# The routed experts' sums: started from gathered rows of x and bias and scattered to the output, instead of turned back by matrix products

## The edit

The output is no longer brought back into order on TensorE. SyncE stores x to a DRAM tensor `x_rows`. 16 small matmuls with two columns each give, for every sorted place, its token's number and its expert; VectorE casts them to int32. GpSimd issues for each sorted tile an indirect gather of x's rows into `ys` and one of the bias rows into `bias_s`, eight in all, and then adds the two. The steps add to these sums. After the last step of a tile GpSimd issues an indirect scatter of its rows to `out`. The transposes of `perm` and of the one-hot matrix, the cuts of `ys`, the matmuls of L1665 and L1670, the addition of x and SyncE's stores of the output are gone. The diff, without the declarations:

```diff
@@ -411,7 +406,6 @@
             load_item(WO + 2, 0)
             sp.wait_ge(masked, 8 * G)
             sp.wait_ge(pv_done, 2 * G)
-            sp.dma_start(bias_f, bias_in).then_inc(bias_loaded, 16)
             sp.dma_start(sort_c, sort_in).then_inc(sort_loaded, 16)
             load_item(WO + 3, 1)
             with sp.Fori(9, ITEMS // 2) as m:
@@ -419,9 +413,8 @@
                 load_item(2 * m + 1, 1)
 
             for t in range(T):
-                sp.wait_ge(result, t + 1)
-                sp.dma_start(out[t * P:(t + 1) * P, :], x_res[:, t, :]).then_inc(out_stored, 16)
-            sp.wait_ge(out_stored, 16 * T)
+                sp.wait_ge(xn_ready, 2 * T + t + 1)
+                sp.dma_start(x_rows[t * P:(t + 1) * P, :], x_res[:, t, :]).then_inc(x_stored, 16)
 
 
         @block.gpsimd
@@ -503,8 +496,24 @@
                 nc.gpsimd.tensor_tensor(xn_lo[:, t, :], xn[:, t, :], xn_hi[:, t, :], ALU.subtract).then_inc(
                     xn_lo_cut, 1)
             pool.wait_ge(o_out, T)
-            pool.wait_ge(perm_ready, T)
-            nc.gpsimd.memset(ys, 0.0).then_inc(ys_zero, 1)
+            pool.wait_ge(x_stored, 16 * T)
+            pool.wait_ge(index_ready, 2)
+            for i in range(T):
+                nc.gpsimd.indirect_dma_start(ys[:, i * D:(i + 1) * D], None, x_rows,
+                                             bass.IndirectOffsetOnAxis(row_of[:, i:i + 1], 0)).then_inc(x_sorted[i], 16)
+                nc.gpsimd.indirect_dma_start(bias_s[:, i * D:(i + 1) * D], None, bias_in,
+                                             bass.IndirectOffsetOnAxis(expert_of[:, i:i + 1], 0)).then_inc(
+                                                 bias_sorted[i], 16)
+            for i in range(T):
+                rows = slice(i * D, (i + 1) * D)
+                pool.wait_ge(x_sorted[i], 16)
+                pool.wait_ge(bias_sorted[i], 16)
+                nc.gpsimd.tensor_tensor(ys[:, rows], ys[:, rows], bias_s[:, rows], ALU.add).then_inc(ys_ready, 1)
+            for i in range(T):
+                pool.wait_ge(e_added, EXPERTS + i)
+                nc.gpsimd.indirect_dma_start(out, bass.IndirectOffsetOnAxis(row_of[:, i:i + 1], 0),
+                                             ys[:, i * D:(i + 1) * D], None).then_inc(out_stored, 16)
+            pool.wait_ge(out_stored, 16 * T)
 
 
         @block.scalar
@@ -790,14 +799,6 @@
             for c in range(C):
                 act.wait_ge(sort_hi, c + 1)
                 nc.scalar.activation(xs_hi[:, c, :], bank[4 + c][:], ACT.Copy).then_inc(xs_hi_ready, 1)
-            for t in range(T):
-                act.wait_ge(perm_turned, t + 1)
-                nc.scalar.activation(permT[:, t, :], bank[4 + t][:].bitcast(F16)[:, 0:512], ACT.Copy).then_inc(
-                    permT_ready, 1)
-
-            for t in range(T):
-                act.wait_ge(e_added, EXPERTS + t)
-                nc.scalar.activation(ys_hi[:, t, :], ys[:, t * D:(t + 1) * D], ACT.Copy).then_inc(ys_hi_cut, 1)
 
 
         @block.vector
@@ -1205,12 +1206,8 @@
             then(nc.vector.scalar_tensor_tensor(gate_lo[:], small[:, 24:56], W_SCALE, gate_hi[:], ALU.mult,
                                                 ALU.subtract))
 
-            dve.wait_ge(bias_loaded, 16)
-            then(nc.vector.tensor_scalar(bias_hl[0], bias_f[:], 1.0, None, ALU.mult))
-            nc.vector.tensor_tensor(bias_hl[1], bias_f[:], bias_hl[0], ALU.subtract)
             dve.wait_ge(sort_loaded, 16)
             nc.vector.tensor_copy(before, sort_c[:, SC_BEFORE:SC_BEFORE + P])
-            nc.vector.tensor_copy(ident_h, ident[:])
             residual(3, o_out, bank[0:4], 1.0 / (W_SCALE * O_SCALE))
 
 
@@ -1242,12 +1239,15 @@
             then(nc.vector.tensor_tensor(cand[:], onehot[:], counts, ALU.mult))
             nc.vector.tensor_copy(starts, bank[1][:, T * EXPERTS:T * EXPERTS + EXPERTS + 1])
             then(nc.vector.tensor_reduce(place, cand[:], AX.X, ALU.add))
+            nc.vector.tensor_copy(names[:, :, 0], sort_c[:, SC_PLACE:SC_PLACE + T])
+            nc.vector.tensor_copy(names[:, :, 1], first[:]).then_inc(named, 1)
             for t in range(T):
                 nc.vector.tensor_scalar(perm[:, t, :], iota, place[:, t:t + 1], None, ALU.is_equal).then_inc(
                     perm_ready, 1)
-            dve.wait_ge(choice_turned, 1)
-            nc.vector.tensor_copy(oneT, bank[2][0:EXPERTS, :].rearrange("e (t n) -> e t n", t=T)).then_inc(
-                choice_T, 1)
+            dve.wait_ge(indexed, 1)
+            of = bank[3][:, 0:2 * T].rearrange("p (t k) -> p t k", t=T)
+            nc.vector.tensor_copy(row_of, of[:, :, 0]).then_inc(index_ready, 1)
+            nc.vector.tensor_copy(expert_of, of[:, :, 1]).then_inc(index_ready, 1)
 
 
             ends = starts[:, 1:EXPERTS]
@@ -1284,26 +1284,15 @@
                 nc.vector.tensor_copy(xs_lo[:, c, :], bank[c][:]).then_inc(xs_lo_ready, 1)
 
 
-            def ys_lo_part(t):
-                dve.wait_ge(ys_hi_cut, t + 1)
-                nc.vector.tensor_tensor(ys_lo[:, t, :], ys[:, t * D:(t + 1) * D], ys_hi[:, t, :],
-                                        ALU.subtract).then_inc(ys_lo_cut, 1)
-
-            dve.wait_ge(ys_zero, 1)
             dve.wait_ge(steps_ready, 1)
             for n in range(STEPS):
                 e = step_expert(n, mybir.EngineType.DVE)
                 rows = ys[:, bass.ds((n - e) * D, D)]
+                dve.wait_ge(ys_ready, min(n + 1, T))
                 dve.wait_ge(e_unit, n + 1)
                 wait(dve, e_added, n)
                 nc.vector.scalar_tensor_tensor(rows, bank[n % 4][:], step_mask[:, n:n + 1], rows, ALU.mult,
                                                ALU.add).then_inc(e_added, 1)
-                if n >= EXPERTS:
-                    ys_lo_part(n - EXPERTS)
-            ys_lo_part(T - 1)
-            for t in range(T):
-                dve.wait_ge(moe_out, t + 1)
-                nc.vector.tensor_tensor(x_res[:, t, :], bank[4 + t][:], x_res[:, t, :], ALU.add).then_inc(result, 1)
 
 
         @block.tensor
@@ -1622,16 +1611,13 @@
                 mm = nc.tensor.matmul(bank[1][:, T * EXPERTS:T * EXPERTS + EXPERTS + 1], ones_b[:], below[:, t, :],
                                       start=(t == 0), stop=(t == T - 1), skip_group_check=True)
             mm.then_inc(counted, 1)
-            for t in range(T):
-                mm = nc.tensor.transpose(bank[2][0:EXPERTS, t * P:(t + 1) * P], onehot[:, t, :], ident[:])
-            mm.then_inc(choice_turned, 1)
 
 
             for part, done, where in ((xn_hi, sort_hi, 4), (xn_lo, sort_lo, 0)):
                 for c in range(C):
                     if part is xn_lo and c == 0:
                         pe.wait_ge(xn_lo_cut, T)
-                        pe.wait_ge(choice_T, 1)
+                        pe.wait_ge(index_ready, 2)
                     for t in range(T):
                         if part is xn_hi and c == 0:
                             pe.wait_ge(xn_hi_cut, t + 1)
@@ -1639,12 +1625,15 @@
                         mm = nc.tensor.matmul(bank[where + c][:], part[:, t, c * P:(c + 1) * P], perm[:, t, :],
                                               start=(t == 0), stop=(t == T - 1))
                     mm.then_inc(done, 1)
-            for t in range(T):
-                pe.wait_ge(xs_hi_ready, t + 1)
-                for i in range(T):
-                    mm = nc.tensor.transpose(bank[4 + t][:].bitcast(F16)[:, i * P:(i + 1) * P],
-                                             perm[:, t, i * P:(i + 1) * P], ident_h)
-                mm.then_inc(perm_turned, 1)
+                    if part is xn_hi and c == 0:
+                        pe.wait_ge(named, 1)
+                        for i in range(T):
+                            for t in range(T):
+                                mm = nc.tensor.matmul(bank[3][:, 2 * i:2 * i + 2], perm[:, t, i * P:(i + 1) * P],
+                                                      names[:, t, :], start=(t == 0), stop=(t == T - 1),
+                                                      skip_group_check=True)
+                        mm.then_inc(indexed, 1)
+            pe.wait_ge(xs_hi_ready, T)
 
 
             pe.wait_ge(steps_ready, 1)
@@ -1657,28 +1646,6 @@
                                         (we_hi[:, bass.ds(e * ITEM + c * 512, 512)],
                                          we_lo[:, bass.ds(e * ITEM + c * 512, 512)])) for c in range(C)]
                       ).then_inc(e_unit, 1)
-
-
-            pe.wait_ge(permT_ready, T)
-            for t in range(T):
-                for hl in range(2):
-                    nc.tensor.matmul(bank[4 + t][:], oneT[:, t, :], bias_hl[hl], start=(hl == 0), stop=False,
-                                     skip_group_check=True)
-            def back(t, i):
-                for part in (ys_hi, ys_lo):
-                    last = i == T - 1 and part is ys_lo
```

(36 more changed lines are left out.)

## The program it belongs to

```python
def _L1_ffn_ref(x, gate_w, gate_b, expert_w, expert_b):
    xf = x.reshape(-1, x.shape[-1])
    gate_logits = xf @ gate_w.T + gate_b
    gates = jax.nn.softmax(gate_logits, axis=-1)
    selected = jnp.argmax(gates, axis=-1)
    out = jnp.zeros((xf.shape[0], expert_w.shape[1]), dtype=xf.dtype)
    for j in range(expert_w.shape[0]):
        yj = xf @ expert_w[j].T + expert_b[j]
        out = out + jnp.where((selected == j)[:, None], yj, 0.0)
    return out.reshape(*orig_shape[:-1], expert_w.shape[1])
...
x = x + _L1_ffn_ref(_layernorm(x, axis=-1), L1_ffn_gate_w, L1_ffn_gate_b, L1_ffn_expert_w, L1_ffn_expert_b)
```

## Baseline

| what | value |
|---|---|
| time, median of 3 runs (lowest to highest) | 639.45 us (639.31 to 639.61) |
| the profiled execution: time, span | 638.16 us, 636.4 us |
| TensorE busy over the span | 94% |
| 586.0 to 589.0 us (sort begins): TensorE busy, granted clock | 2.80 us, 0.50 |
| 589.0 to 595.7 us (sort): TensorE busy, granted clock | 6.70 us, 0.97 |
| 595.7 to 624.3 us (expert steps): TensorE, VectorE, GpSimd busy; clock | 28.60, 8.71, 0.00 us; 1.00 |
| 624.3 to 636.4 us (end): TensorE, VectorE, GpSimd busy; clock | 8.87, 4.81, 0.00 us; 1.00 |
| GpSimd addition, 128x512 float32 (L454, earlier stage), mean | 1287 ns |
| last low part of `xn` on GpSimd (L503): start, duration | 584.13 us, 1.15 us |

### Profiler output for the unedited kernel

The page is one execution under the profiler, slowest core; times in us unless marked ns, Lnnn a source line. Parts: engine busy times, 40 slices in busy tenths (PEclk is TensorE's granted clock), DMA queues, the critical chain, the costliest instruction groups (busy, mean ns, idle before and its releaser), DMA issues.

```text
span 636.4 us, 11432 instructions
## 1 busy us (share of the span) xinstructions
PE 601.3 (94%) x3021; PEld 286.0 (45%) x3022; DVE 454.5 (71%) x1083; ACT 409.5 (64%) x1115; POOL 260.8 (41%) x203
## 2 busy tenths in 40 slices
PE   8999999999998999997899999999998999996997
PEld 7445444444443444442444444444444444444443
DVE  5898876566677778786888888888887636377434
ACT  4878245555552777778999999999995534343201
POOL 0490014444400355557877777777774000003000
PEclk9999999999999999999999999999999999998999
DMA  8921104244420397877999989889899664510001
GB/s 260 420 88 67 66 1 161 93 176 179 168 67 0 63 234 172 227 165 137 192 182 181 169 167 174 168 169 171 170 170 209 224 252 165 230 67 1 1 2 66
DMA packets 179604, 93.43 MB, mean 147 GB/s; under 512 B 170345, under 2 KB 170473, under 8 KB 175729
## 3 DMA queue, kind: packets, MB, share of 16 engines
q1 hardware_dynamic: 178992, 91.97, 57.3%
q10 hardware_dynamic: 576, 1.05, 0.4%
HBM read 50.00 MB, written 1.05 MB: 80 GB/s over the span
## 4 chain that ended last, share of the span: by engine, by line
POOL 27%; issue 26%; PE 25%; DVE 13%; ACT 4%; DMA 3%; POOLq 1%; ACTq 0%; SPq 0%; DVEq 0%
PE bank L1316 21%; POOL arena L489 21%; POOL arena L479 5%; DMA arena<-in_stream 2%; PE bank L1639 1%; PE bank L1670 1%; DVE ln_st L820 1%; ACT bank L538 1%; DVE arena L816 1%; DVE arena L1010 1%; DMA arena<-in_ffn_scale 1%; DVE arena L968 1%; DVE arena L848 1%; DVE arena L1002 1%; DVE arena L856 1%
## 5 line engine op out<-in xcount | busy, mean ns | idle before, releaser
L1316 PE MATMUL bank<-arena 128*128 128x512 f16 (+1 forms) x2448 | 545.0, 379 | 22.3 <-DVE arena L1142 12.7
L1316 PEld LDWEIGHTS bank<-arena 128*128 128x128 f16 (+1 forms) x2448 | 235.2, 98 | 310.3 <-issue 32.0
L489 POOL TENSOR_TENSOR arena<-arena 128x512 f16<-128x512 f32 x128 | 148.2, 1158 | 46.3 <-ACT arena L735 45.4
L740 ACT ACTIVATE arena<-arena,lift 128x512 f32<-128x512 f32 x128 | 91.8, 717 | 14.2 <-DVE lift L1164 10.0
L816 DVE SCALAR_TENSOR_TENSOR arena<-arena 128x512 f16<-128x512 f32 (+1 forms) x104 | 72.4, 749 | 34.7 <-ACT arena L518 34.7
L1161 DVE CUSTOM_DVE_ANT_0 arena<-bank,arena 128x512 f32<-128x512 f32 x128 | 87.6, 685 | 4.8 <-POOL arena L489 4.5
L518 ACT ACTIVATE arena<-arena 128x512 f16<-128x512 f32 (+1 forms) x104 | 57.7, 615 | 40.3 <-PE bank L1316 33.8
L735 ACT ACTIVATE arena<-arena 128x512 f16<-128x512 f32 x128 | 78.5, 614 | 0.0
L479 POOL TENSOR_TENSOR arena<-arena 128x512 f16<-128x512 f32 x32 | 44.7, 1395 | 68.6 <-DVE arena L1080 68.6
L538 ACT ACTIVATE bank<-bank 128x128 f32<-128x128 f32 x192 | 50.5, 263 | 25.2 <-PE bank L1316 21.7
L503 POOL TENSOR_TENSOR arena<-arena 128x512 f16<-128x512 f32 x4 | 4.6, 1158 | 93.9 <-ACT arena L777 88.9
(11 more groups left out here) (150 smaller groups left out, 481.5 us busy)
## 6 DMA issues: line engine op xcount, KB each, us to landing
arena<-in_stream SPq DMA_DIRECT2D x28, 1024.0 KB, 5.0
arena<-in_ffn_scale SPq DMA_DIRECT2D x11, 768.0 KB, 4.8
arena<-in_ffn_int SPq DMA_DIRECT2D x11, 512.0 KB, 3.3
arena<-arena SPq DMA_TRANSPOSE x160, 3.3
arena<-in_nat SPq DMA_DIRECT2D x2, 1024.0 KB, 10.1
arena<-in_stream SPq DMA_DIRECT2D x4, 256.0 KB, 5.8
arena<-in_stream ACTq DMA_DIRECT2D x4, 256.0 KB, 5.9
arena<-in_x SPq DMA_DIRECT2D x1, 1024.0 KB, 8.6
```

The costliest lines, as they stand in the source:

```text
L489: nc.gpsimd.tensor_tensor(p_nat[u][:, S2:2 * S2], xn[:, (u + 2) % 4, :], p_nat[u][:, 0:S2], ALU.subtract).then_inc(p_lo, 1)
L740: nc.scalar.activation(xn[:, (u + 2) % 4, :], xn[:, (u + 2) % 4, :], ACT.Exp, bias=lift[:, u % 4:u % 4 + 1], scale=-1.0, accum_out=psum_p[ ...
L1316: mm = nc.tensor.matmul(out_ap, w, m, start=start and n == 0, stop=stop and n == 3 * len(pairs) - 1, skip_group_check=True)
```

## Expected

TensorE was taken to bound the experts' steps, with a tail behind them. Last addition near 625.9, scatter landed at 629.4, 6.5 before 635.9: 639.45 - 6.5 = 633.0 us, 8 times in 10 between 630.8 and 638.5.

## On the chip

The edit saved 0.98% of the run time.

The changed kernel takes 633.15 us (median of 5 runs, 631.68 to 635.22) against 639.45 us: a ratio of 0.9902, 95% interval 0.9878 to 0.9926, so 1% faster. Its profiled execution took 633.45 us with a span of 631.6 us; that of the kernel before took 638.16 us with 636.4 us. The spans differ by 4.8 us, the medians by 6.3 us. Spans are given to 0.1 us, and so are the sums made with them.

The account below looks back on a forecast made before the run.

Parts of the forecast that it names:

- the chain behind the last addition into the sums: After the last addition at 625.12: 32 products back, addition of x, a store; result complete at 635.9; the change removes it.
- The scatter behind the last addition: At the kernel's end: one indirect scatter, 1.5 us assumed for GpSimd's issue plus 2.0 for landing, landing at 629.4.
- The work ahead of the steps: Before the experts' steps: two small copies and 16 two-column products add 0.8 us; the removed transposes hardly help.
- The gathers: Between indices and sums: eight issues at up to 1.8 us each must not hold TensorE, which needs no addition until 606.8.
- The slower side: Gather issues at 3.5 us each: first sum at 620.3, steps stall 13.5, time about 648.5 us; chance of slower 0.11.

## Looking back

### Why the prediction was right, and which of its terms were not

The forecast of 633.0 us met 633.15, and the main cause is the one it named: the chain behind the last addition into the sums. Before, 32 products, the addition of x and a store came after it, and 11.3 us passed from that addition to the end of the span; with one scatter it is 4.4 us. With the products back put in again and the gathers kept, the kernel took 638.69 us, against 639.27 for the kernel before on the same chip. That run also splits the 6.9 us: 4.9 us for the products back, the copy and the store against the scatter, and 2.0 us for the eight bias products, which had stood on the path for 1.8 to 1.9 us between the last step and the products back.

- **The scatter behind the last addition: right, nearly by size.** The forecast had 1.5 us for its issue, an assumption, and 2.0 us for its landing, 3.5 us in all. It started 0.28 us after the addition and landed 2.7 us after its start, 3.0 us in all; the issue itself (0.97 us) lies within the 2.7. Not in the sum was what follows a landing: 1.4 us to the end of the span, against 0.4 us before. GpSimd closes its program with a DRAIN, which took 1.06 us there; in the kernel before SyncE's came last, and it took 0.01 us. With plain stores in place of the scatters, which leave the rows in sorted order, it was 0.4 us again, the end cost 2.5 us in place of 4.4, and the time was 631.58 us. So the tail as a whole shrank by 6.9 us where the forecast had 7.3, by two errors that partly cancel. The Trainium skill (DMA: Bandwidth & Descriptors, Anatomy of one DMA — SWDGE (gpsimd) path) fits a transfer issued by GpSimd with 2.0 us plus bytes / 436e3, which gives 2.6 us for 256 KB as an estimate. The scatter's 2.7 us agrees; the gathers' 3.5 to 4.1 us, also for 256 KB, do not. The Trainium skill (Perfetto Trace Analysis, DMA Instruction — SWDGE (GPSIMD)) says that the end of such an instruction in a profile is the end of its making descriptors, the orders for the DMA engines, and not the end of the data's movement. This trace agrees in that the instruction ends after 0.97 us and the data land 2.7 us after its start.
- **The work ahead of the steps: the term that was mis-sized.** The forecast counted 0.8 us for two small copies on VectorE and 16 two-column products on TensorE. The steps began 2.0 us later. The sort begins 0.18 us later, which is about what the copies take, and the small products hold up its next product by 0.47 us (588.04 to 588.51), 0.65 us in all, so the 0.8 itself was nearly right. What the sum left out is TensorE's clock, the other 1.4 us: in the kernel before it rose from 1.2 to 2.4 GHz 3.0 to 3.5 us after the sort's first product, in the changed one 6.0 to 6.5 us after it, and the last 28 products took 8.30 us in place of 6.9 (587.86, which is 1.66 us behind the first, to 594.80). The same late rise stands in all five profiles with the small products behind the sort's first group. With them moved behind the fourth group it came after 2.5 to 3.0 us, and the sort took 8.85 us in place of 10.43. The steps then began only 0.36 us earlier, because VectorE waited 4.4 us for the indices; that kernel took 634.81 us. Putting back the four transposes of the one-hot matrix ahead of the sort did not move the rise.
- **The gathers: off the path, as forecast.** The forecast allowed each of the eight issues 1.8 us; the pitch is 1.25 us. For the landing it allowed 2.0 us, and the gathers took 3.5 to 4.1 us, which the shorter pitch more than made up for: the first addition came at 601.24, and 606.8 was allowed. Without gathers and additions the kernel took 632.80 us, and the steps began 11.24 us after the sort's first product in place of 11.31. There was room: in the kernel with the indices 4 us later, the first addition came 7.0 us after the steps' start and TensorE still ran its 132 products without a gap.
- **The slower side did not come.** Its 648.5 us needed 3.5 us per issue; the pitch was 1.25 us.
- **What the hit owes to luck.** By the terms the span should have fallen by 6.5 us; in the pair of profiles it fell by 4.8. The medians differ by 6.3 because the profiled execution of the kernel before took 638.16 us, 1.3 below its median of 639.45, and that of the changed kernel 633.45, 0.3 above its median. Whole times of one kernel spread by about 3 us and go with TensorE's mean granted clock: of 13 runs of the kernel before on one chip, the six at 0.995 took 637.37 to 638.61 us, the two at 0.992 639.27 and 639.38, the five at 0.989 639.73 to 640.29. The profiled one was at 0.995, so it is one of the quicker ones. Part of the spread lies ahead of everything that was changed: in the eight profiles the sort begins anywhere between 586.2 and 588.6 us, and the five that begin it after 587.2 all have another stretch of the lower clock near 202 us, which the other three lack. Where the slower executions of the kernel before have theirs wasn't seen, since only one of them is in the trace. So the mechanism was right, but that the number was met to 0.15 us is luck: the clock's 1.4 us and the DRAIN's 1.0 us, which were in no term, were made up for by a scatter that came 0.5 us cheaper and by which executions the medians fell on.

### What to carry to other kernels

When the last stage ends in a permutation made by matrix products, ask what of it stands behind the last sum, small starting products included: here one scatter of 256 KB made that chain 6.9 us shorter, 4.4 us in place of 11.3, while the gathers that prepare it hid under products that needed no result yet. Price an inserted instruction not only by its own length: here sixteen tiny products between large ones cost 0.5 us themselves and 1.4 us more by a later rise of TensorE's clock. And before moving such a piece, look at who waits for it in program order: moved later, the indices held VectorE for 4.4 us, and 1.2 of the 1.6 us that the sort had won were lost to its late casts. And ask which engine ends the program: with GpSimd's scatters last, its DRAIN added 1.0 us behind the landing.

### What the runs showed of the hardware that I had not expected

- With 16 two-column products behind the first four 512-column ones, TensorE stayed at 1.2 GHz for 6.0 to 6.5 us of records without idle time (five profiles). Without them it left that level after 3.0 to 3.5 us (one profile), and with them behind the sixteenth 512-column product after 2.5 to 3.0 us (two profiles). Each profile is one execution; why is not shown.
- An indirect gather or scatter of 128 rows of 2 KB occupies GpSimd for 0.95 to 1.19 us, and the next one starts 0.30 us later. In the changed kernel the gathers of x landed 3.5 to 3.7 us after their start, those of the bias, which read only eight different rows, after 3.6 to 4.1 us, and the scatters after 2.7 to 2.8 us, although all move 256 KB. Whether the eight rows make the small difference among the gathers is not shown. The first gather starts 0.95 us after its indices are cast (588.91 to 589.86), a scatter 0.28 us after its addition.
- A span that ends with scatters by GpSimd ends 0.8 us after the last landing where GpSimd issued 4 transfers (its DRAIN 0.40 us), and 1.4 to 1.5 us after it where it issued 12 (DRAIN 1.06 us, four profiles). One that ends with SyncE's stores ends 0.4 us after it (three profiles, DRAIN 0.01 us).
